# A new queue order, other bank assignments and row-wise normalisation in layer 0 of a two-layer attention kernel

## The chip, the cores and the metric

One core of one Trainium2 chip. The metric is the device time of the whole program in microseconds, lower is better. Five engines work side by side, each through a queue of its own that is run strictly in order: TensorE (PE; its weight loads are shown apart as PEld), VectorE (DVE), ScalarE (ACT), GpSimd (POOL) and SyncE (SP, which issues the DMAs). They meet at semaphores alone.

## The reference, cut to what matters

The input x is 128 x 256 x 256. Each of two layers group-normalises x, runs attention along rows and adds the result to x. Layer 0, the one that is changed:

```python
x = (pair_rep - mu) * rsqrt(var + EPS) * ln_w + ln_b        # after a group norm
q, k, v = proj(wq), proj(wk), proj(wv)                      # 4 heads of 64 channels, 256 rows of 256
g = sigmoid(proj(wg_w) + wg_b)
scores = einsum('bhcij,bhcik->bhijk', q, k) * scale + bias[:, :, None, :, :]
a = softmax(scores, axis=-1)
o = g * einsum('bhijk,bhcik->bhcij', a, v)
return einsum('oc,bcij->boij', wrep_w, o) + wrep_b          # added to x
```

Products in float32 are kept exact enough by splitting an operand into a high and a low part and summing three matmuls (`matmul_split`, lines 124 to 126).

## The kernel before

It has three parts: a first pass over the image for statistics and biases (`first_pass`, until about 417 us), `layer0` (until about 2695 us) and `layer1`. The change touches `layer0` alone.

Layer 0 takes the 256 rows of the image in 128 **pairs** of rows. Each engine has a function `pair(t, k, has)` in which the steps of a round stand in the order of its queue; `k + 2` in it means that this step works on the pair two ahead. A loop runs 4 pairs per turn, with rounds before and after for filling and emptying. The orders are written out by hand; the tables `NORMALISED`, `SCORES`, `BIASED` and so on (class `Turns`) repeat the same orders as lists of (step, pairs ahead), from which each semaphore value is counted.

The steps of a pair, with the letters used below (r is the row in the pair, j the half of the heads or channels):

- POOL **normalise** (lines 743 to 769): six operations in a chain on both rows at once, 128x512: subtract the mean, times rstd, times ln_w, plus ln_b, write the high part, write the low part. `xf` has one buffer, `xn` two.
- PE **Q, K, G** (lines 808 to 867; two groups each, 3 matmuls of 512 columns) and **V** (two groups, 6 of 256 columns) on the full 128x128 array, called the full form; **O**, the output projection (6 of 512).
- PE **S**, the scores of row r and heads 2j, 2j+1 (line 890): 24 matmuls in 12 steps, in two halves of 64 rows (64x128).
- PE **T**, the transposes of the probabilities (line 919): 32 small ones in 16 rows of the trace, also 64x128.
- PE **AV**, attention times values (line 954): 128x64.
- DVE: biased (B, line 1108, adds the bias and takes the row maximum), inverse (I, 1116), the low parts of q, k (1121, 1127) and o (1149), half of the copies of T (1135), gated (1143), residual (1158), statistics of y (1170) and now and then a join of them (1185).
- ACT: exponentials (1018), the high parts of q, k and o (1026, 1032, 1038), v (1044), the gate (1050) and the other half of the copies of T (1058).
- POOL **divide** (D, line 741): probabilities times the inverse, 2 operations of 128x256 for each of 8 (row, head).

PSUM: S uses banks 2 to 5, T banks 6 and 7, and everything else, Q, K, G, V, AV and O, shares banks 0 and 1. Which of these groups writes which of the two is in the table `R_BANK`. A group may start when the group before it in the same bank has been read out: `queries`, `keys`, `values`, `gates`, `attend` and `project_out` hold one such wait each. Gate buffers are two deep, so `gates_out` of pair p waits for `gated` of pair p-2.

On SP, a round issues the load of a pair (x, ln_w, ln_b), the store of y and a second load of x for the residual. The load waits until line 760 has read the same one of two buffers (line 698).

Of the kernel before, what the change touches and what calls it, by code (L numbers as in the profile page):

```python
# [613 lines left out]
def layer0(nc, m, x, ln_w, ln_b, x1, stats, pair_bias):  # L614
# [6 lines left out]
    AHEAD = 4  # L621
# [4 lines left out]
    NORMALISED = Turns(PAIRS, [(3, 2), (4, 2), (5, 2), (0, 3), (1, 3), (2, 3)])  # L626
    DIVIDED = Turns(PAIRS, [((0, 2), 0), ((0, 0), 0), ((0, 1), 0), ((1, 0), 0), ((1, 3), 0), ((1, 2), 0), ((1, 1), 0), ((0, 3), 1)])
    QUERIES = Turns(PAIRS, [(1, 3), (0, 3)])
    KEYS = Turns(PAIRS, [(1, 3), (0, 4)])
    GATES = Turns(PAIRS, [(0, 2), (1, 3)])  # L630
    VALUES = Turns(PAIRS, [(1, 2), (0, 3)])
    SCORES = Turns(PAIRS, [((1, 1), 2), ((1, 0), 2), ((0, 1), 3), ((0, 0), 3)])
    TURNED = Turns(PAIRS, [((1, 1), 1), ((1, 0), 1), ((0, 1), 2), ((0, 0), 2)])
    ATTENDED = Turns(PAIRS, [(0, 1), (1, 1)])
    QUERIES_HIGH = Turns(PAIRS, [(0, 2), (1, 3)])
    KEYS_HIGH = Turns(PAIRS, [(0, 3), (1, 3)])
    GATES_OUT = Turns(PAIRS, [(1, 2), (0, 2)])
    VALUES_OUT = Turns(PAIRS, [(0, 2), (1, 2)])
    OUTPUT_HIGH = Turns(PAIRS, [(1, 0), (0, 1)])
    EXPS = Turns(PAIRS, [((1, 3), 1), ((1, 2), 1), ((0, 2), 2), ((0, 3), 2), ((0, 0), 2), ((0, 1), 2), ((1, 1), 2), ((1, 0), 2)])  # L640
    TURNED_OUT_ACT = Turns(PAIRS, [((0, 1), 1), ((0, 0), 1), ((1, 1), 1), ((1, 0), 1)])
    TURNED_OUT_DVE = Turns(PAIRS, [((1, 0), 1), ((0, 1), 2), ((0, 0), 2), ((1, 1), 2)])
    QUERIES_LOW = Turns(PAIRS, [(0, 3), (1, 4)])
    KEYS_LOW = Turns(PAIRS, [(0, 4), (1, 4)])
    BIASED = Turns(PAIRS, [((1, 1), 2), ((1, 3), 2), ((1, 0), 2), ((0, 2), 3), ((0, 3), 3), ((0, 0), 3), ((0, 1), 3), ((1, 2), 3)])
    INVERSES = Turns(PAIRS, [((0, 0), 2), ((1, 0), 2), ((0, 1), 2), ((1, 3), 2), ((1, 2), 2), ((1, 1), 2), ((0, 3), 3), ((0, 2), 3)])
    GATED = Turns(PAIRS, [(0, 1), (1, 1)])
    OUTPUT_LOW = Turns(PAIRS, [(0, 1), (1, 1)])
    R_BANK = {("AV", 0): 1, ("AV", 1): 0, ("G", 0): 0, ("G", 1): 0, ("K", 0): 1, ("K", 1): 0, ("Q", 0): 1, ("Q", 1): 1, ("V", 0): 1, ("V", 1): 1, "OUT": 0}
    with ExitStack() as ctx:  # L650
# [43 lines left out]
        def _(sp):  # L694
            def load(t, k):
                p, i = UNROLL * t + k, k % 2
                at = bass.ds(ROWS * p, ROWS)
                wait(sp, xn_step, NORMALISED.count(p - 2, 3))
# [29 lines left out]
            over_rows(sp, PAIRS, UNROLL, pair, ahead=4, behind=1, ends=2)  # L728
# [5 lines left out]
        def _(pool):  # L734
# [9 lines left out]
            def normalise(t, k, part):  # L744

                p, i = UNROLL * t + k, k % 2
                whole, high, low = xf[:], xn[0][:, k % 2], xn[1][:, k % 2]
                of_rows = lambda of: of.rearrange("p (r c) -> p r c", r=1).broadcast_to([P, ROWS, W])
                if part == 0:
                    pool.wait_ge(loaded[i], 48 * (UNROLL // 2 * t + k // 2 + 1))  # L750
                    wait(pool, xn_step, NORMALISED.count(p - 1, 5))
                    nc.gpsimd.tensor_tensor(whole, xt[:, i], of_rows(m.mean[:]), ALU.subtract).then_inc(xn_step, 1)
                    return
                pool.wait_ge(xn_step, NORMALISED.count(p, part - 1))
                if part == 1:
                    nc.gpsimd.tensor_tensor(whole, whole, of_rows(m.rstd[:]), ALU.mult).then_inc(xn_step, 1)
                elif part == 2:
                    nc.gpsimd.tensor_tensor(whole, whole, wt[:, k % 2], ALU.mult).then_inc(xn_step, 1)
                elif part == 3:
                    nc.gpsimd.tensor_tensor(whole, whole, bt[:, k % 2], ALU.add).then_inc(xn_step, 1)  # L760
                elif part == 4:
# [3 lines left out]
                    wait(pool, v_mm, VALUES.count(p - 2, 0, 1))  # L765
# [5 lines left out]
            def pair(t, k, has):  # L771
                if has(0):
                    divide(t, k, 0, 2)
                    divide(t, k, 0, 0)
                if has(2):
                    normalise(t, k + 2, 3)
                    normalise(t, k + 2, 4)
                if has(0):
                    divide(t, k, 0, 1)
                    divide(t, k, 1, 0)  # L780
                if has(2):
                    normalise(t, k + 2, 5)
# [15 lines left out]
        def _(pe):  # L798
# [6 lines left out]
            def queries(t, k, j):  # L805

                p = UNROLL * t + k
                pe.wait_ge(xn_step, NORMALISED.count(p, 5))
                if j == 0:
                    if exists(p - 2):  # L810
                        pe.wait_ge(o_ready, GATED.count(p - 2, 0))
                    elif exists(p - 1):
                        pe.wait_ge(v_ready, VALUES_OUT.count(p - 1, 1))
                    else:
                        pe.wait_ge(q_ready, QUERIES_LOW.count(p, 1))
                else:
                    pe.wait_ge(k_ready, KEYS_LOW.count(p, 0))
                both_rows(b_r[R_BANK["Q", j]], [w[:, 0, j] for w in m.wqk], k).then_inc(q_mm, 1)

            def keys(t, k, j):  # L820

                p = UNROLL * t + k
                pe.wait_ge(xn_step, NORMALISED.count(p, 5))
                if j == 0:
                    if exists(p - 1):
                        pe.wait_ge(v_ready, VALUES_OUT.count(p - 1, 0))
                    elif exists(p - 1):
                        pe.wait_ge(q_ready, QUERIES_LOW.count(p - 1, 0))
# [996 lines left out]
```

## Time and profile before

| | |
|---|---|
| time, median of 3 runs | 4595.77 us (4595.33 to 4597.5) |
| the profiled execution | 4594.25 us, its span 4592.4 us |
| busy over the span | PE 95%, PEld 74%, DVE 85%, ACT 81%, POOL 76% |
| stretch of layer 0 in steady state | about 500 to 2660 us |
| layer 1 in steady state | about 2800 to 4570 us |

The profile is of one execution. The start column of a timeline is in us from the span's start, the second number is the time from start to end of the row; matmuls are pipelined, so a row's duration is longer than the time until the next one may start, and the distance between two starts tells what a matmul takes from the engine.

### The profile page before, as it was taken

The numbers are of one execution on the slowest core, as the hardware profiler recorded it, in microseconds if no ns is written. First come the engines' busy times: TensorE is split into PE (matmuls) and PEld (weight loads), VectorE is DVE, ScalarE is ACT, GpSimd is POOL, SyncE is SP. The second block draws the span as 40 slices with busy tenths as digits, with TensorE's granted clock in tenths as the row PEclk, the third lists the DMA queues.
The fourth block names the chain that finished last, engine by engine and source line by source line (L and its number), as shares of the span: only waits on it lengthen the run. The fifth ranks groups of instructions, "written<-read, shape, count | busy, mean of one in ns | idle before, by whom it ended". The sixth has DMA issues, their size and how long they took to land. (4 is left out here: it accounts for less than half of the span.)

```text
span 4592.4 us, 163657 instructions
## 1 busy us (share of the span) xinstructions
PE 4361.3 (95%) x51255; PEld 3389.8 (74%) x51255; DVE 3907.3 (85%) x12844; ACT 3729.7 (81%) x11384; POOL 3507.4 (76%) x5286
## 2 busy tenths in 40 slices
PE   5557999999999999999999979999999999999998
PEld 1124777777777777777777758888888888888887
DVE  5443899999999999999999968888888888888887
ACT  2225898999899898999899868888888888888886
POOL 3443888888888888888888837777777777777776
PEclk8778999999999999999999989999999999999999
DMA  9997122222222222222222211111111111111111
GB/s 353 357 356 254 59 81 69 80 69 80 73 76 79 70 80 69 80 71 78 77 73 80 69 47 51 55 55 55 55 55 55 55 55 55 55 55 55 55 55 36
DMA packets 255931, 417.27 MB, mean 91 GB/s; under 512 B 20852, under 2 KB 158712, under 8 KB 243448
## 3 DMA queue, kind: packets, MB, share of 16 engines
q1 hardware_dynamic: 255736, 415.20, 26.5%
q8 instruction: 57, 0.93, 0.1%
q14 instruction: 138, 1.13, 0.1%
HBM read 342.77 MB, written 72.35 MB: 90 GB/s over the span
## 5 line engine op out<-in xcount | busy, mean ns | idle before, releaser
L1725 POOL TENSOR_SCALAR l_probs<-l_probs,l_inv 128x256 f32<-128x256 f32 x2048 | 949.3, 485 | 432.2 <-DVE l_inv L1626 432.2
L741 POOL TENSOR_SCALAR l_probs<-l_probs,l_inv 128x256 f32<-128x256 f32 x2048 | 1060.7, 537 | 264.1 <-DVE l_inv L1116 247.6
L1527 ACT ACTIVATE l_probs<-bank,l_neg_max 128x256 f32<-128x256 f32 x2048 | 945.7, 488 | 93.6 <-DVE l_neg_max L1620 93.3
L1018 ACT ACTIVATE l_probs<-l_probs,l_neg_max 128x256 f32<-128x256 f32 x2048 | 1011.0, 500 | 0.0
L1108 DVE CUSTOM_DVE_ANT_0 l_probs<-bank,bias 128x256 f32<-128x256 f32 x2048 | 751.5, 418 | 65.7 <-PE bank L890 60.3
L1636 DVE TENSOR_TENSOR l_probs_t<-bank,bias 128x512 f32<-128x512 f32 x1024 | 659.1, 686 | 71.7 <-PE bank L1447 66.8
L1620 DVE TENSOR_REDUCE l_neg_max<-bank 128x2 f32<-128x512 f32 x1024 | 660.6, 678 | 1.9 <-PE bank L1431 1.9
L954 PE MATMUL bank<-l_probs_t,l_v 128*64 128x256 f32 x4096 | 499.3, 386 | 0.8 <-ACT l_v L1044 0.8
L1527 ACT ACTIVATION_READ_ACCUMULATOR l_probs<-bank,l_neg_max 128x1 f32 x2048 | 449.9, 220 | 0.0
L954 PEld LDWEIGHTS bank<-l_probs_t,l_v 128*64 128x64 f32 x4096 | 272.0, 137 | 206.1 <-ACT l_probs_t L1058 70.5
L1018 ACT ACTIVATION_READ_ACCUMULATOR l_probs<-l_probs,l_neg_max 128x1 f32 x2048 | 392.8, 192 | 0.0
L1447 PEld LDWEIGHTS bank<-ident,l_probs 64*128 64x128 f32 x8192 | 293.4, 138 | 110.3 <-issue 60.0
L1447 PE MATMUL bank<-ident,l_probs 64*128 64x64 f32 x8192 | 363.4, 228 | 6.5 <-DVE l_probs_t L1636 5.6
L1135 DVE COPY l_probs_t<-bank 128x512 f32<-128x512 f32 x512 | 348.7, 681 | 11.3 <-PE bank L919 4.6
L919 PEld LDWEIGHTS bank<-ident,l_probs 64*128 64x128 f32 x8192 | 311.6, 139 | 57.5 <-issue 57.4
L919 PE MATMUL bank<-ident,l_probs 64*128 64x64 f32 x8192 | 344.6, 224 | 7.3 <-POOL l_probs L741 5.5
L890 PE MATMUL bank<-l_k_high,l_q_high 64*128 64x256 f32 x2048 | 342.8, 331 | 3.0 <-DVE l_k_low L1127 1.5
L890 PEld LDWEIGHTS bank<-l_k_high,l_q_high 64*128 64x128 f32 x2048 | 191.8, 184 | 191.6 <-issue 109.6
L1058 ACT ACTIVATE l_probs_t<-bank 128x512 f32<-128x512 f32 x512 | 303.6, 593 | 15.1 <-PE bank L919 6.7
L576 POOL TENSOR_TENSOR fp_ln_w<-fp_x,fp_ln_w 128x2048 f32<-128x2048 f32 x32 | 144.5, 4514 | 215.4 <-PE bank L465 215.4
L1626 DVE RECIPROCAL l_inv<-l_total 128x2 f32<-128x2 f32 x1024 | 148.8, 157 | 176.2 <-ACT l_probs L1527 153.8
L124 PE MATMUL bank<-l_xn_high,w_qk_high 128*128 128x256 f32 x1024 | 291.2, 284 | 2.5 <-ACT l_gate L1576 1.2
(207 smaller groups left out, 13454.4 us busy)
## 6 DMA issues: line engine op xcount, KB each, us to landing
fp_x<-in_x_dram SPq DMA_DIRECT2D x32, 1024.0 KB, 6.4
fp_ln_w<-in_L_conv_ln_w_dram SPq DMA_DIRECT2D x32, 1024.0 KB, 8.6
fp_ln_b<-in_L_conv_ln_b_dram SPq DMA_DIRECT2D x32, 1024.0 KB, 11.3
l_x<-in_x_dram SPq DMA_DIRECT2D x128, 256.0 KB, 3.1
l_ln_w<-in_L_conv_ln_w_dram SPq DMA_DIRECT2D x128, 256.0 KB, 3.4
l_ln_b<-in_L_conv_ln_b_dram SPq DMA_DIRECT2D x128, 256.0 KB, 4.0
l_x_again<-in_x_dram SPq DMA_DIRECT2D x128, 256.0 KB, 2.9
x<-l_y SPq DMA_DIRECT2D x128, 256.0 KB, 2.1
```

The lines of the kernel that those rows point to most:

```text
L741: last = nc.gpsimd.tensor_scalar(probs[:, r, h, c], probs[:, r, h, c], inv[:, r, h, c:c + 1], 1.0, ALU.mult, ALU.mult)
L890: last = nc.tensor.matmul(b_s[2 * chunk + j][:, c * W:(c + 1) * W], q[a][channels, k % 2, chunk, r, c * P:(c + 1) * P], kk_[b][channels, k ...
L919: last = nc.tensor.transpose(m.turned[:, half, at:at + HALF], probs[rows_of, r, h, qc, kc * P:(kc + 1) * P], m.ident[rows_of, rows_of])
L954: last = nc.tensor.matmul(b_r[R_BANK["AV", r]][D0 * j:D0 * (j + 1), chunk * W:(chunk + 1) * W], v[:, k % 2, r, kc, h * D0:(h + 1) * D0], p ...
L1018: last = nc.scalar.activation(probs[:, r, h, c], probs[:, r, h, c], ACT.Exp, bias=neg_max[:, r, h, c:c + 1], scale=-1.0, accum_out=total[: ...
L1108: last = nc.vector.tensor_tensor_reduce(out=probs[:, r, h, c], in0=b_s[h][:, c * W:(c + 1) * W], in1=m.bias0[:, c, h], scale=-1.0, scalar= ...
L1135: nc.vector.tensor_copy(of_half(probs_t[:, r, 2 * chunk:2 * chunk + 2]), m.turned[:, 1].rearrange("p (x j) -> p x j", j=HALF)).then_inc(t_ ...
L1447: last = nc.tensor.transpose(m.turned[:, half, at:at + HALF], probs[rows_of, h, qc, kc * P:(kc + 1) * P], m.ident[rows_of, rows_of])
L1527: last = nc.scalar.activation(probs[:, h, c], b_s[h % 4][:, c * W:(c + 1) * W], ACT.Exp, bias=neg_max[:, h, c:c + 1], accum_out=total[:, h ...
L1620: nc.vector.tensor_reduce(neg_max[:, h], b_s[h % 4][:].rearrange("p (a c) -> p a c", a=KC), AX.X, ALU.max, negate=True).then_inc(max_ready, 1)
L1636: nc.vector.tensor_tensor(of_half(probs_t[:, k % 2, heads]), m.turned[:, half].rearrange("p (x j) -> p x j", j=HALF), of_half(m.bias1[:, h ...
L1725: last = nc.gpsimd.tensor_scalar(probs[:, h, c], probs[:, h, c], inv[:, h, c:c + 1], 1.0, ALU.mult, ALU.mult)
```

## The change

- **Queue orders.** The order inside the round is new on PE, ACT, DVE and POOL, and pairs run at most 3 ahead (`AHEAD = 3` for 4).
- **Banks.** `R_BANK` is new: before, bank 0 had AV of row 1, both G, K1 and O, and bank 1 had AV of row 0, K0, both Q and both V. Now bank 0 has AV of row 1, K0, both Q and both V, and bank 1 has AV of row 0, both G, K1 and O. With the orders the waits for a bank change too.
- **Normalisation by row.** The six POOL operations run for each row by itself: twelve of 128x256, spread between the divisions. V of a row waits for that row alone.
- **Loads.** `load` stands in SP's queue seven pairs ahead, for four; the number of buffers (2) and the condition of the wait (line 760 done for pair p-2) are the same, so SP now waits for pair k+5 before it stores pair k.

The diff, cut to its core:

```diff
-    AHEAD = 4
+    AHEAD = 3
-    NORMALISED = Turns(PAIRS, [(3, 2), (4, 2), (5, 2), (0, 3), (1, 3), (2, 3)])
+    NORMALISED = Turns(PAIRS, [((1, 0), 3), ((0, 4), 2), ((0, 5), 2), ((0, 0), 3), ((1, 1), 3), ((0, 1), 3), ...
-    R_BANK = {("AV", 0): 1, ("AV", 1): 0, ("G", 0): 0, ("G", 1): 0, ("K", 0): 1, ("K", 1): 0, ("Q", 0): 1, ("Q", 1): 1, ("V", 0): 1, ("V", 1): 1, "OUT": 0}
+    R_BANK = {("AV", 0): 1, ("AV", 1): 0, ("G", 0): 1, ("G", 1): 1, ("K", 0): 0, ("K", 1): 1, ("Q", 0): 0, ("Q", 1): 0, ("V", 0): 0, ("V", 1): 0, "OUT": 1}
...
-                if has(4) and not (isinstance(t, int) and UNROLL * t + k + 4 < 2):
-                    load(t, k + 4)
+                if has(7) and not (isinstance(t, int) and UNROLL * t + k + 7 < 2):
+                    load(t, k + 7)
...
-            def normalise(t, k, part):
+            def normalise(t, k, r, part):
-                whole, high, low = xf[:], xn[0][:, k % 2], xn[1][:, k % 2]
+                whole, high, low = xf[:, r], xn[0][:, k % 2, r], xn[1][:, k % 2, r]
...
             def keys(t, k, j):
                 if j == 0:
                     if exists(p - 1):
-                        pe.wait_ge(v_ready, VALUES_OUT.count(p - 1, 0))
+                        pe.wait_ge(v_ready, VALUES_OUT.count(p - 1, 1))
...
                 else:
                     if exists(p - 1):
-                        pe.wait_ge(g_ready, GATES_OUT.count(p - 1, 0))
+                        pe.wait_ge(g_ready, GATES_OUT.count(p - 1, 1))
```

PE's round as the code has it, in order, with the pair in brackets:

- before: G0(+2) S11(+2) T11(+1) Q1(+3) K1(+3) S10(+2) T10(+1) V1(+2) O(0) AV0(+1) S01(+3) T01(+2) Q0(+3) AV1(+1) T00(+2) V0(+3) G1(+3) S00(+3) K0(+4)
- after: S00(+2) G0(+2) AV1(0) T00(+1) S01(+2) V1(+2) G1(+2) K0(+3) K1(+3) T11(+1) S11(+2) Q0(+3) AV0(+1) T10(+1) S10(+2) V0(+3) O(0) Q1(+3) T01(+2)

(S11 is S of row 1 and half 1, T likewise; the digit of V and AV is the row.)

**First place.** PE around the second AV of a round. In the kernel before, the transposes stand behind the scores or AV and ahead of a group of the full form (here V):

```order
L919 MATMUL bank6<-ident,l0_probs 128x64 x16
L124 MATMUL bank1<-l0_xn_high,wqk_high 128x512
L125 MATMUL bank1<-l0_xn_low,wqk_high 128x512
L126 MATMUL bank1<-l0_xn_high,wqk_low 128x512
L954 MATMUL bank0<-l0_probs_t,l0_v 64x256 x8
L919 MATMUL bank6<-ident,l0_probs 128x64 x16
L124 MATMUL bank1<-wv_t_high,l0_xn_high 128x256
```

In the changed kernel the scores follow each of the four T of a round (lines 924 and 895 are its numbers for 919 and 890):

```order
L124 MATMUL bank<-l_xn_high,wqk_high 128x512
L125 MATMUL bank<-l_xn_low,wqk_high 128x512
L126 MATMUL bank<-l_xn_high,wqk_low 128x512
L930 ISA
L933 REGISTER_ALU
L959 MATMUL bank<-l_probs_t,l_v 64x256 x8
L37 REGISTER_ALU
L924 MATMUL bank<-ident,l_probs 128x64 x16
L37 REGISTER_ALU
L895 MATMUL bank<-l_k_high,l_q_high 128x256 x2
```

What moved: S to T, three times in a round, has gone, and T to S, four times, has come.

**Second place.** PE behind V of row 1, with bank numbers. Before, O with its six matmuls in bank 0 stands between V and the next user of bank 1, which is AV:

```order
L125 MATMUL bank1<-wv_t_low,l0_xn_high 128x256
L126 MATMUL bank1<-wv_t_high,l0_xn_low 128x256
L124 MATMUL bank0<-l0_o_high,wrep_t_high 128x512
L125 MATMUL bank0<-l0_o_low,wrep_t_high 128x512
L126 MATMUL bank0<-l0_o_high,wrep_t_low 128x512
L124 MATMUL bank0<-l0_o_high,wrep_t_high 128x512
L125 MATMUL bank0<-l0_o_low,wrep_t_high 128x512
L126 MATMUL bank0<-l0_o_high,wrep_t_low 128x512
L954 MATMUL bank1<-l0_probs_t,l0_v 64x256 x8
```

After, G1 with three matmuls stands between V1 and K0, both in bank 0, and K0 with three between G1 and K1, both in bank 1:

```order
L126 MATMUL bank0<-wv_t_high,l0_xn_low 128x256
L124 MATMUL bank1<-l0_xn_high,wg_t_high 128x512
L125 MATMUL bank1<-l0_xn_low,wg_t_high 128x512
L126 MATMUL bank1<-l0_xn_high,wg_t_low 128x512
L830 ISA
L124 MATMUL bank0<-l0_xn_high,wqk_high 128x512
L125 MATMUL bank0<-l0_xn_low,wqk_high 128x512
L126 MATMUL bank0<-l0_xn_high,wqk_low 128x512
L124 MATMUL bank1<-l0_xn_high,wqk_high 128x512
L125 MATMUL bank1<-l0_xn_low,wqk_high 128x512
```

What moved: four groups of the full form now stand in a row, and two of them come back to a bank after one group.

**Third place.** POOL, a part of a round before and then the same part of the work after:

```order
L741 TENSOR_SCALAR l_probs<-l_probs,l_inv 128x256 x2
L37 REGISTER_ALU
L752 TENSOR_TENSOR l_xf<-l_x,mean 128x512
L754 ISA
L756 TENSOR_TENSOR l_xf<-l_xf,rstd 128x512
L738 REGISTER_ALU
L741 TENSOR_SCALAR l_probs<-l_probs,l_inv 128x256 x2
```

```order
L741 TENSOR_SCALAR l_probs<-l_probs,l_inv 128x256 x2
L37 REGISTER_ALU
L751 TENSOR_TENSOR l_xf<-l_x,mean 128x256
L753 ISA
L755 TENSOR_TENSOR l_xf<-l_xf,rstd 128x256
L738 REGISTER_ALU
L741 TENSOR_SCALAR l_probs<-l_probs,l_inv 128x256 x2
L753 REGISTER_ALU
L755 TENSOR_TENSOR l_xf<-l_xf,rstd 128x256
```

What moved: each normalising operation is halved, and its halves lie at different places among the divisions.

## Rows read from the trace of the kernel before

**Rows 1.** Busy time by stretch: us and instructions per engine, PEclk, DMA share, GB/s.

```profile
600.00:2100.00 1500.00, 1500.00 (x15437) 1114.48 (x15433) 1404.62 (x5313) 1353.25 (x3947) 1302.13 (x1887) 1.00 0.23 75
```

**Rows 2.** Timeline, PE, steady state of layer 0: start, us, engine, line, operation, out<-in.

```profile
1501.23 0.39 PE L124 MATMUL bank<-wv_t_high,l_xn_high 128*128 128x256 f32 x1
...
1502.04 0.39 PE L124 MATMUL bank<-l_o_high,wrep_t_high 128*128 128x512 f32 x1
...
1503.53 1.95 PE L954 MATMUL bank<-l_probs_t,l_v 128*64 128x256 f32 x16
1505.41 0.39 PE L890 MATMUL bank<-l_k_high,l_q_high 64*128 64x256 f32 x2
...
1506.23 0.66 PE L919 MATMUL bank<-ident,l_probs 64*128 64x64 f32 x16
1506.82 0.50 PE L124 MATMUL bank<-l_xn_high,wqk_high 128*128 128x512 f32 x1
1507.15 0.40 PE L125 MATMUL bank<-l_xn_low,wqk_high 128*128 128x512 f32 x1
...
1507.71 1.95 PE L954 MATMUL bank<-l_probs_t,l_v 128*64 128x256 f32 x16
1509.59 0.71 PE L919 MATMUL bank<-ident,l_probs 64*128 64x64 f32 x16
1510.23 0.38 PE L124 MATMUL bank<-wv_t_high,l_xn_high 128*128 128x256 f32 x1
...
1511.04 0.40 PE L124 MATMUL bank<-l_xn_high,wg_t_high 128*128 128x512 f32 x1
...
1511.83 0.39 PE L890 MATMUL bank<-l_k_high,l_q_high 64*128 64x256 f32 x2
...
1512.73 0.50 PE L124 MATMUL bank<-l_xn_high,wqk_high 128*128 128x512 f32 x1
...
1518.71 0.39 PE L124 MATMUL bank<-wv_t_high,l_xn_high 128*128 128x256 f32 x1
```

**Rows 3.** Timeline, PE, end of layer 0, its only T ahead of S.

```profile
2668.73 0.65 PE L919 MATMUL bank<-ident,l_probs 64*128 64x64 f32 x16
2669.20 0.36 PE L890 MATMUL bank<-l_k_high,l_q_high 64*128 64x256 f32 x2
...
2669.87 0.28 PE L890 MATMUL bank<-l_k_high,l_q_low 64*128 64x256 f32 x2
```

**Rows 4.** Timeline, PE, layer 1: transposes right behind queries of the full form.

```profile
3604.28 0.71 PE L1447 MATMUL bank<-ident,l_probs 64*128 64x64 f32 x16
3604.92 0.39 PE L1431 MATMUL bank<-l_k_high,l_q_high 32*128 32x256 f32 x4
```

**Rows 5.** Timeline, ACT: reading out V of row 1, then G1.

```profile
1502.24 0.60 ACT L1044 ACTIVATE l_v<-bank 128x512 f32<-128x512 f32 x1 [0.73 <-PE bank L126]
...
1511.93 0.69 ACT L1050 ACTIVATE l_gate<-bank,wg_b_half 128x512 f32<-128x512 f32 x1
```

**Rows 6.** Timeline, start of layer 0: S released by DVE's last B.

```profile
452.90 0.08 DVE L1108 DVE_READ_ACCUMULATOR2_ANT l_neg_max<- 128x1 f32 x1
...
453.03 0.19 PEld L890 LDWEIGHTS bank<-l_k_high,l_q_high 64*128 64x128 f32 x2 [1.68 <-DVE l_neg_max L1108]
```

**Rows 7.** Groups of POOL: line, op, shapes, count, busy us, mean ns, idle before.

```profile
L741 POOL TENSOR_SCALAR l_probs<-l_probs,l_inv 128x256 f32<-128x256 f32 x2048 | 1060.7, 537 | 264.1 <-DVE l_inv L1116 247.6 <-issue 1.0
...
L758 POOL TENSOR_TENSOR l_xf<-l_xf,l_ln_w 128x512 f32<-128x512 f32 x128 | 165.2, 1291 | 0.2
...
L576 POOL TENSOR_TENSOR fp_ln_w<-fp_x,fp_ln_w 128x2048 f32<-128x2048 f32 x32 | 144.5, 4514 | 215.4 <-PE bank L465 215.4
L767 POOL TENSOR_SCALAR l_xn_high<-l_xf 128x512 fp32r<-128x512 f32 x128 | 79.6, 622 | 44.9 <-POOL l_xf L760 44.9
```

**Rows 8.** Timeline, DVE: the low part of o, twice in a round.

```profile
1508.22 0.73 DVE L1149 TENSOR_TENSOR l_o_low<-l_o,l_o_high 128x512 fp32r<-128x512 f32 x1
...
1515.05 1.26 DVE L1149 TENSOR_TENSOR l_o_low<-l_o,l_o_high 128x512 fp32r<-128x512 f32 x1
```

More of the change, by code:

```diff
@@ L640, in layer0 @@
[L640 to L645, printed above, removed]
@@ L697, in load @@
                 at = bass.ds(ROWS * p, ROWS)
-                wait(sp, xn_step, NORMALISED.count(p - 2, 3))
+                wait(sp, xn_step, NORMALISED.count(p - 2, (0, 3), (1, 3)))
                 sp.dma_start(xt[:, i], x[:, at, :]).then_inc(loaded[i], 16)
@@ L727, in pair @@
                     load_again(t, k + 2)
-            over_rows(sp, PAIRS, UNROLL, pair, ahead=4, behind=1, ends=2)
+            over_rows(sp, PAIRS, UNROLL, pair, ahead=7, behind=1, ends=2)
             for i in range(BUFS):
@@ L764, in normalise @@
                     wait(pool, g_mm, GATES.count(p - 2, 0, 1))
-                    wait(pool, v_mm, VALUES.count(p - 2, 0, 1))
+                    wait(pool, v_mm, VALUES.count(p - 2, r))
                     pool.nop(nofuse=True)
@@ L851, in values @@
                 p = UNROLL * t + k
-                pe.wait_ge(xn_step, NORMALISED.count(p, 5))
+                pe.wait_ge(xn_step, NORMALISED.count(p, (r, 5)))
                 if r == 0:
@@ L933, in attend @@
                     elif exists(p + 1):
[L934 to L947 removed]
+                        pe.wait_ge(v_ready, VALUES_OUT.count(p + 1, 1))
                     elif exists(p - 1):
@@ L1189, in pair @@
                 if has(2):
-                    inverse(t, k + 2, 0, 0)
+                    biased(t, k + 2, 0, 2)
+                    biased(t, k + 2, 0, 1)
+                    biased(t, k + 2, 0, 0)
+                if has(3):
+                    keys_low(t, k + 3, 0)
+                    keys_low(t, k + 3, 1)
+                if has(1):
+                    transposed_out(t, k + 1, 1, 1)
+                if has(2):
+                    biased(t, k + 2, 1, 3)
+                    inverse(t, k + 2, 0, 2)
+                if has(0):
+                    output_low(t, k, 1)
+                if has(3):
+                    queries_low(t, k + 3, 0)
+                if has(2):
+                    biased(t, k + 2, 1, 2)
+                if has(1):
+                    gated(t, k + 1, 0)
+                if has(2):
+                    biased(t, k + 2, 1, 0)
+                    inverse(t, k + 2, 0, 3)
                     biased(t, k + 2, 1, 1)
-                    biased(t, k + 2, 1, 3)
-                    biased(t, k + 2, 1, 0)
                 if has(1):
                     transposed_out(t, k + 1, 1, 0)
+                if has(2):
+                    inverse(t, k + 2, 0, 0)
+                    inverse(t, k + 2, 0, 1)
                 if has(0):
                     residual(t, k)
-                if has(1):
-                    gated(t, k + 1, 0)
+                if has(3):
+                    queries_low(t, k + 3, 1)
+                if has(2):
+                    transposed_out(t, k + 2, 0, 1)
                 if has(0):
```

299 lines of the change are left out of this document (145 added, 154 removed).

## The prediction

> **What bounds the kernel now.** I read the busy times by stretch first. Between 600 and 2100 us, the steady part of layer 0, PE is busy all of the 1500 us at the full granted clock (1.00, the 2.4 GHz level), DVE 1405, ACT 1353, POOL 1302 [rows 1].  A busy PE need not be PE at its peak, so next I read its timeline, and there look at the distance between starts. V1, the V ahead of O, starts at 1501.23 and again at 1518.71: a round, one pair of rows, lasts **17.48 us** [rows 2], and 128 of them are 2237 us. Scaled to a round, DVE works 1405/1500 x 17.48 = 16.4 us, ACT 15.8, POOL 15.2. No PE row inside the round has idle time before it: PE never waits for another engine. So layer 0 changes by what PE's round takes, or by a wait that is put into it; the first pass and layer 1 are the same code.
>
> **What PE's round takes with the new order.** What a group takes depends on its neighbours. From differences of starts in [rows 2]:
> - Q ahead of AV and behind T: 1506.82 to 1507.71, 0.89. Its first matmul takes 0.33 (to 1507.15); G behind V and ahead of S takes 0.79 (1511.04 to 1511.83). A middle matmul of 512 columns takes 0.235, as O shows: 1502.04 to 1503.53 is 1.49 for six and a last step that is 0.09 longer. So coming into the full form from another costs 0.10, leaving it 0.09.
> - V behind T: 0.81 (1510.23 to 1511.04; also 1501.23 to 1502.04).
> - AV 1.88, whether S or T follows.
> - S ahead of T 0.82 (1505.41 to 1506.23), ahead of the full form 0.90 (1511.83 to 1512.73).
> - T behind S and ahead of the full form 0.59 (1506.23 to 1506.82); behind AV 0.64 (1509.59 to 1510.23), and behind the full form the same 0.64, in layer 1 [rows 4].
>
> The one thing that the steady round before does not have is T ahead of S, which comes four times in the new round. It stands once in the trace, at the end of the layer: T starts at 2668.73, S at 2669.20, so this T takes 0.47, 0.12 less than the 0.59; S then needs 0.67 to its last step (2669.87) [rows 3]. With the step out to the full form, 0.21 (0.12 and the 0.09 of leaving), an S between T and the full form takes 0.88, and a T between AV or the full form and S takes 0.64 - 0.12 = 0.52.
>
> The new round, group by group: four S of 0.88 (3.52); four T of 0.52 (2.08); two AV (3.76); G0 and Q0, each alone between S and AV, 0.89 each (1.78); V1 and V0 behind S 0.81 each (1.62); G1 and K0 inside the run V1 G1 K0 K1 0.70 each (1.40); K1 ahead of T 0.79; O inside V0 O Q1 1.40; Q1 ahead of T 0.79. The sum is 17.14. Unhindered, PE would gain 17.48 - 17.14 = **0.34 us a round**, 128 x 0.34 = 44 us. Bounds for the new neighbours: if T ahead of S cost a full step out and in like every change of form (0.12 and 0.02 more, four times), the gain is 0.56 smaller and turns into a loss of 0.22; if it were as free as S ahead of T (S shorter by 0.08), it is 0.32 larger. I take the row itself, as it is this very pair of groups.
>
> The Trainium skill says on this (TensorEngine Tiling (Array Packing), Key Properties) that changing the tiling mode, not just the tile, drains TensorE. The 0.10 and 0.09 of the rows agree with it. By that rule alone the twelve changes of form in a round become ten and T to S is free, as both are 64x128.
>
> **What the new bank assignment puts in.** K0 may start when ACT has read V1 out of bank 0, and only G1 lies between them. In the round before, O's 1.49 lay there. Count from the start of G1. ACT starts on V1 0.20 after the next group has started and takes 0.60 (1502.24 against 1502.04) [rows 5], so it ends at 0.80. A weight load of PE started 0.05 after what released it had ended (452.98 to 453.03) [rows 6]; I take 0.05. So K0's weights are loaded from 0.85. G1 takes 0.70, so K0 would have started at 0.70, with its weights loaded one matmul ahead. Now it starts 0.15 late, and its first matmul lasts 0.33 instead of 0.235: 0.25 lost. Then K1 waits for G1 to be read out of bank 1. G1 ends at 0.70, ACT starts 0.19 later and takes 0.69 (1511.93, with S at 1511.83 and 0.09 of that the leaving) [rows 2, 5]: ends at 1.58, released 1.63. K1 would start at 0.85 + 0.33 + 2 x 0.235 = 1.65 with weights loaded from 1.42. They load from 1.63, and its second matmul comes 0.33 after that: 0.08 lost. Together **0.33 us a round**, and the round is 17.14 + 0.33 = 17.47. ACT must be free at 0.20 for this: by its order it has finished the copy of T00 about 0.4 us before. If it is not, the loss grows by as much as it is late; below, the loss can be no less than zero, since the wait is in the code.
>
> **The other users of the two banks.** I laid PE's groups end to end and put each reader behind its group. AV1 to V1 (gated by DVE): AV1 ends at 3.65 of the round, gated starts 0.12 later, ends at 4.5, V1 is due at 5.05. G0 to G1: the ACT step waits for that same gated, ends at 5.2, G1 loads at 5.6. V0 to Q1: 0.3 to spare. AV0 to O: gated comes after the low part of o and a B in DVE's queue; 0.15 to 0.7 to spare. All others have over 0.5. I cost these at nothing; their cover is DVE being on time.
>
> **POOL.** It has 16 divide operations of 0.54 (0.51 with their overlap), ten halves of TENSOR_TENSOR and two of the write of the high part. A half of 256 columns is not in the trace. 512 columns take 1.29 and 2048 take 4.51, so 2.1 ns a column and 0.22 fixed: a half is 0.75, 0.72 with overlap. For the high part, between 0.31 (half of 0.62) and the 0.48 of a usual division, I take 0.40 [rows 7]. Sum: 8.2 + 7.2 + 0.8 = 16.2 us, for 15.2 before. That stays 1.3 under the round and hides beside PE. Upwards, if a half shrank only as much as TENSOR_SCALAR does from 512 to 256 columns (0.48 of 0.62), it would be 1.0, and POOL 18.8.
>
> **Loads, stores, SP.** The load's condition is unchanged; it is issued some 16 us before its data are used. The store of pair k now stands behind a wait that ends about 14 us later; y has four buffers, so nothing asks for it for 70 us. Cost nothing. The start: the first pair takes 11 TENSOR_TENSOR halves and two high parts instead of five and one before K0, about 8.6 for 7.0 us: +1.6 us, once. The filling and emptying rounds may differ by 3 us either way.
>
> **Sum.** Against the profiled execution, 4594.25 us: 128 x (17.47 - 17.48) = -1, start +1.6: 4595. The median of the runs lies 1.5 higher, so 4596 us.
>
> **The rivals.**
> - *Full gain.* ACT reads V1 and G1 out sooner than I count, or the two waits cost less than their late weight loads suggest. For it: 0.15 and 0.08 are small, and a matmul in hand can cover part. Against it: the 0.20 and 0.60 repeat in each round. All of it would give 4596 - 128 x 0.33 = 4554; half, 4575. Chance of a gain beyond 9 us by this 0.26.
> - *T to S free in steady state*, by the drain rule above: four S are 0.08 shorter, the round 17.15, the time 4596 - 128 x 0.32 = 4555. Against it the one pair of rows. Chance 0.04. What the rule needs, S at 0.80 and not 0.88, can be read off the changed trace.
> - *Slower: DVE is late for gated.* DVE's low part of o takes 0.73 or, when it meets POOL on the memory both read, 1.26 [rows 8]. If both are the long one, or a join of statistics lies ahead, gated of AV0 passes its 0.15 and O starts late; the same for AV1, from 0.35 on, and then V1 and, by the gate buffers, G1 too. Each 0.1 us a round is 13 us; a collision more (0.53 less the 0.3 to spare) gives 0.2, 4622. For it: DVE is at 16.4 of 17.5. Chance 0.25.
> - *Slower: POOL becomes the bound* if a half costs 1.0: (18.8 - 17.47) x 128 = +170, 4766. Decides from a half of 0.87 on. Chance 0.05.
> - *Forecast*, gain and waits cancel within 9 us (0.07 us a round): chance 0.40.
>
> **How the numbers follow.** A measurement of this kernel tells 0.2%, 9 us, from no change. Faster 0.26 + 0.04 = 0.30, same 0.40, slower 0.25 + 0.05 = 0.30. The range leaves out POOL as the bound, T to S free and the full gain near 4554 (about 0.1): 4566 to 4640. The forecast alone is 4587 to 4605.
>
> **What would show it.** The distance between two V1 starts: 17.47. T to S at 0.47, S 0.88. K0's first matmul 0.85 after G1's start, for 0.70, with a weight load released by ACT's line for v (1050 in the changed file); K1 by the gate. POOL halves of 0.75 and 16.2 us a round. Wrong would be the forecast if PE waits ahead of V1, O or G1 too, or if K0 starts on time.

## The result, and the profile after

| | before | after |
|---|---|---|
| median of 6 runs each, us | 4595.55 (4590.33 to 4598.92) | 4611.47 (4609.14 to 4615.73) |
| ratio, 95% interval | | 1.004 [1.003, 1.005] |
| profiled execution, us (span) | 4594.25 (4592.4) | 4612.69 (4610.9) |

The change costs 16 us, 0.35%. That lies in the range, but outside the 0.2% within which the likeliest case, "gain and waits cancel", had put it.

The busy times by stretch, answering to [rows 1] (the columns are those of that group):

```profile
600.00:2100.00 1500.00, 1491.87 (x15304) 1077.63 (x15305) 1333.29 (x5267) 1333.53 (x3913) 1349.22 (x2382) 1.00 0.22 75
```

PE has gaps now, 8 us in 1500. DVE works 71 us less than before, though no step of it was taken away: about 12 of them come from rounds that are 0.8% longer, so that fewer fit into the stretch, and 39 are traced in e7; the rest stays open. POOL works 47 us more. The stretch of the PE timeline where the bank waits were expected, for [rows 2]:

```profile
1503.28 0.39 PE L124 MATMUL bank<-wv_t_high,l_xn_high 128*128 128x256 f32 x1
...
1504.09 0.40 PE L124 MATMUL bank<-l_xn_high,wg_t_high 128*128 128x512 f32 x1
1504.33 0.40 PE L125 MATMUL bank<-l_xn_low,wg_t_high 128*128 128x512 f32 x1
1504.56 0.39 PE L126 MATMUL bank<-l_xn_high,wg_t_low 128*128 128x512 f32 x1
1505.03 0.47 PE L124 MATMUL bank<-l_xn_high,wqk_high 128*128 128x512 f32 x1
1505.35 0.40 PE L125 MATMUL bank<-l_xn_low,wqk_high 128*128 128x512 f32 x1
...
1505.82 0.47 PE L124 MATMUL bank<-l_xn_high,wqk_high 128*128 128x512 f32 x1
1506.13 0.39 PE L125 MATMUL bank<-l_xn_low,wqk_high 128*128 128x512 f32 x1
...
1506.69 0.71 PE L924 MATMUL bank<-ident,l_probs 64*128 64x64 f32 x16
1507.21 0.36 PE L895 MATMUL bank<-l_k_high,l_q_high 64*128 64x256 f32 x2
1507.41 0.28 PE L895 MATMUL bank<-l_k_low,l_q_high 64*128 64x256 f32 x2
...
1508.10 0.50 PE L124 MATMUL bank<-l_xn_high,wqk_high 128*128 128x512 f32 x1
```

V 0.81, T ahead of S 0.52 (1506.69 to 1507.21) and S 0.89 (to 1508.10) are as forecast. K0 starts 0.94 after G1 (forecast 0.85), K1 0.79 later, and K1 lasts 0.87 to T. Who lets K0 go shows in ACT's timeline (v is line 1050, the gate 1056) and in the weight loads:

```profile
1504.29 0.60 ACT L1050 ACTIVATE l_v<-bank 128x512 f32<-128x512 f32 x1 [0.34 <-PE bank L126]
1504.99 0.69 ACT L1056 ACTIVATE l_gate<-bank,wg_b_half 128x512 f32<-128x512 f32 x1
```

```profile
1505.00 0.19 PEld L124 LDWEIGHTS bank<-l_xn_high,wqk_high 128*128 128x128 f32 x1 [0.49 <-issue]
1505.79 0.19 PEld L124 LDWEIGHTS bank<-l_xn_high,wqk_high 128*128 128x128 f32 x1 [0.26 <-POOL l_xf L757]
```

The copy of V1 ends at 1504.89 and K0's weights load at 1505.00, 0.11 later; the tanh ends at 1505.68 and K1's load at 1505.79, again 0.11. The releaser in the second bracket, POOL, is an inference from the last event seen; K1 reads the normalised input, and the last part of that before it was written by 1500.51.

Most rounds take 17.57 us from O to O. But every fourth takes 17.85 (17.80 to 17.86). The excess lies at one place, between T01 and S00, here 0.78 apart instead of 0.52:

```profile
1391.38 0.40 PE L126 MATMUL bank<-l_xn_high,wqk_low 128*128 128x512 f32 x1
1391.70 0.71 PE L924 MATMUL bank<-ident,l_probs 64*128 64x64 f32 x16
1392.48 0.39 PE L895 MATMUL bank<-l_k_high,l_q_high 64*128 64x256 f32 x2
```

There PE's loop over four pairs ends: the trace has its branch at 1391.82, 0.12 after T01's first row, for 0.21 us, then register operations and S00's waits, until S00's first weight load at 1392.45, 0.63 after the branch began. The 16 rows of T01 last only 0.5. In the kernel before the branch stands among S00's rows, and every fourth round is 17.49 like the rest (up to 17.55 where statistics are joined).

**The ledger** between the profiled executions, 18.5 us of span: from O of pair 0 to O of pair 120 19.4, of which 0.08 a round is 9.6, the branch 29 x 0.27 = 7.8 and the rounds in which the loops begin 1.8 (one of 21.59 before; 21.90 and 19.14 after); ahead of it 0.9 (the first subtraction 2.8 earlier, from there to O of pair 0 3.7 more); from there to the end of the last AV 8.2 less; and layer 1 6.4 more (1898.5 to 1904.9), in code that the change doesn't touch. In the other runs that last stretch took 1899 to 1902 us, so some 3 to 4 of the 6.4 are scatter; the rest stays open.

In the rounds in which the loops begin, two things add up in the kernel before: PE's first branch takes 3.46 us (at 546.38, for 0.21 in the later rounds), which leaves PE idle for 2.37, and behind that the granted clock averages 0.66 from 550 to 555. PE works at the 1.2 GHz level for a part of that (matmuls of 512 columns start 0.43 apart, from 553.94 to 554.37, for 0.23), which is about the rest of the 4.1. In the changed kernel PE's first branch takes 0.31, but POOL stands still for 3.40 behind its own, and later one operation of DVE takes 3.99:

```profile
535.58 3.99 DVE L1158 TENSOR_TENSOR l_o_low<-l_o,l_o_high 128x512 fp32r<-128x512 f32 x1
```

PE is idle for 1.92 and 1.78 after them, and the clock averages 0.66 from 540 to 545. Why these pauses differ from kernel to kernel is not shown.

POOL's groups, for [rows 7] (columns as there):

```profile
L741 POOL TENSOR_SCALAR l_probs<-l_probs,l_inv 128x256 f32<-128x256 f32 x2048 | 1050.8, 527 | 243.9 <-DVE l_inv L1125 242.6
...
L759 POOL TENSOR_TENSOR l_xf<-l_xf,l_ln_b 128x256 f32<-128x256 f32 x256 | 189.9, 742 | 0.0
...
L751 POOL TENSOR_TENSOR l_xf<-l_x,mean 128x256 f32<-128x256 f32 x256 | 189.2, 739 | 64.4 <-DMA l_ln_b<-in_L_conv_ln_b_dram 60.7 <-issue 3.4
...
L766 POOL TENSOR_SCALAR l_xn_high<-l_xf 128x256 fp32r<-128x256 f32 x256 | 105.2, 411 | 3.7 <-PE bank L126 3.3 <-POOL l_xf L759 0.3
```

A half takes 0.74 and the high part 0.41 (forecast 0.75 and 0.40), and POOL works 1349.22/1500 x 17.64 = 15.9 us a round (forecast 16.2). And DVE's low part of o, for [rows 8], both of one round and the group's mean:

```profile
1500.22 0.84 DVE L1158 TENSOR_TENSOR l_o_low<-l_o,l_o_high 128x512 fp32r<-128x512 f32 x1
...
1509.47 0.67 DVE L1158 TENSOR_TENSOR l_o_low<-l_o,l_o_high 128x512 fp32r<-128x512 f32 x1
...
L1158 DVE TENSOR_TENSOR l_o_low<-l_o,l_o_high 128x512 fp32r<-128x512 f32 x256 | 193.6, 756 | 0.3 <-ACT l_o_high L1044 0.2
```

### The profile page after: what moved, and what is told of

It is laid out like the page before. It is cut to its first block and busy times, and to the rows that moved or that the text cites. A ratio compares the mean times of both kernels' runs of the same rounds, so it can differ in the third digit from the quotient of the medians.

```text
span 4610.9 us, 165680 instructions
## 1 busy us (share of the span) xinstructions
PE 4369.3 (95%) x51255; PEld 3350.9 (73%) x51255; DVE 3822.7 (83%) x12844; ACT 3717.4 (81%) x11384; POOL 3594.9 (78%) x6054
## 5 line engine op out<-in xcount | busy, mean ns | idle before, releaser
L924 PEld LDWEIGHTS bank<-ident,l_probs 64*128 64x128 f32 x8192 | 293.5, 138 | 196.7 <-issue 196.7
L1458 PEld LDWEIGHTS bank<-ident,l_probs 64*128 64x128 f32 x8192 | 293.8, 138 | 109.9 <-issue 59.6
L1458 PE MATMUL bank<-ident,l_probs 64*128 64x64 f32 x8192 | 363.8, 229 | 6.2 <-DVE l_probs_t L1647 5.3
L924 PE MATMUL bank<-ident,l_probs 64*128 64x64 f32 x8192 | 363.5, 229 | 4.6 <-POOL l_probs L741 4.2
L895 PE MATMUL bank<-l_k_high,l_q_high 64*128 64x256 f32 x2048 | 332.1, 320 | 1.7 <-issue 0.2
L125 PE MATMUL bank<-l_xn_low,w_qk_high 128*128 128x256 f32 x1024 | 290.8, 284 | 0.0
```

Of the source, the lines that this page charges most:

```text
L125: nc.tensor.matmul(out, lh, rl, start=False, stop=False)
L924: last = nc.tensor.transpose(m.turned[:, half, at:at + HALF], probs[rows_of, r, h, qc, kc * P:(kc + 1) * P], m.ident[rows_of, rows_of])
L1458: last = nc.tensor.transpose(m.turned[:, half, at:at + HALF], probs[rows_of, h, qc, kc * P:(kc + 1) * P], m.ident[rows_of, rows_of])
```

## The experiments

"Mean round" is the time from the O of pair 20 to the O of pair 100, divided by 80. Ratios are to the kernel before, with their 95% interval.

| run | us, median | ratio | mean round |
|---|---|---|---|
| before | 4595.55 | | 17.49 |
| after | 4611.47 | 1.004 [1.003, 1.005] | 17.64 |
| e1 cut behind Q1 | 4607.37 | 1.0028 [1.0016, 1.004] | 17.57 |
| e2 before, cut behind T11 | 4595.2 | 0.9998 [0.999, 1.0007] | 17.49 |
| e3 short reads | 4568.66 | 0.9942 [0.9928, 0.9956] | 17.25 |
| e4 T11 between | 4602.88 | 1.0018 [1.0009, 1.0027] | 17.59 |
| e5 G1 in T's bank | 4596.36 | 1.0008 [0.9999, 1.0017] | 17.49 |
| e6 the same, cut behind Q1 | 4590.35 | 0.9995 [0.9986, 1.0004] | 17.44 |
| e7 normalisation whole | 4606.44 | 1.0032 [1.002, 1.0044] | 17.64 |
| e8 loads four ahead | 5545.57 | 1.2077 [1.2058, 1.2095] | 25.24 |
| e9 e6 with G0's tanh by rows | 4556.11 | 0.9916 [0.9902, 0.993] | 17.18 |
| e10 short V0, one run | 4609.71 | | 17.63 |
| e11 before, loads seven ahead | 4594.37 | 0.9997 [0.9987, 1.0007] | 17.49 |

### e3: what do the two bank waits cost?

```diff
 def values_out(t, k, r):
+    if r == 1 and not (isinstance(p, int) and p < 2):
+        activation(v[:, k % 2, r, 0, 0:64], b_r[...][:, 0:64], ACT.Copy)...; return
 def gates_out(t, k, j):
+    if j == 1 and not (isinstance(p, int) and p < 2):
+        activation(gate[:, k % 2, j, 0, 0:64], b_r[...][:, 0:64], ACT.Tanh, ...)...; return
```

> The changed kernel with ACT's copy of V1 and its tanh of G1 cut to 64 of 512 columns from the third pair on (the rest of v and gate is left as it is, so that part of the computation is left out). The copy then takes about 0.25 us for 0.60, so bank 0 is free about 0.35 sooner and bank 1 too. Theory (the round is 17.57 because K0 starts 0.24 late and K1's weights wait for the gate): K0 starts 0.70 after G1 and the round is 17.57 less 0.42, about 17.15, every fourth 17.4: 4611 - 54 = 4557. Rival (DVE's queue or POOL holds PE as soon as the bank waits are gone): a wait appears ahead of V1, O or G1 and the round stays above 17.35, 4583 or more.

```profile
1366.65 0.40 PE L124 MATMUL bank<-l_xn_high,wg_t_high 128*128 128x512 f32 x1
...
1367.35 0.39 PE L124 MATMUL bank<-l_xn_high,wqk_high 128*128 128x512 f32 x1
...
1368.04 0.44 PE L124 MATMUL bank<-l_xn_high,wqk_high 128*128 128x512 f32 x1
```

These are G1, K0 and K1 in PE's timeline: K0 now starts 0.70 after G1, K1 0.69 after that. The round is 17.19, every fourth 17.42, and the time 43 us under the changed kernel (expected 54). So the two waits cost 17.57 - 17.19 = 0.38 a round, and without them the new order gains 0.30 over the old, about as forecast (0.34). K1 is still held a little: its weights load at 1367.97, 0.10 behind the shortened tanh, and its first matmul takes 0.28 for 0.235, so the full price of the waits is nearer 0.42. The rounds give 49 of the expected 54 us; O of pair 0 comes 4.5 later in this run than in the changed kernel. Nothing else of DVE or POOL is close enough behind to hold PE at 17.35.

### e1, e2, e10: the branch

e1 is the changed kernel, e2 the one before, each with the same sequence of work and another cut; e10 shortens the copy for which Q1 waits.

```diff
 # e1, PE's pair(); TURNED turned round to match
+    if has(1): transposes(t, k + 1, 0, 1)      # at the head
     if has(2): scores(t, k + 2, 0, 0) ...
-    if has(2): transposes(t, k + 2, 0, 1)      # at the end
 # e2, the kernel before; GATES, SCORES, TURNED to match
-    gates(t, k + 2, 0); scores(t, k + 2, 1, 1); transposes(t, k + 1, 1, 1)   # at the head
+    gates(t, k + 3, 0); scores(t, k + 3, 1, 1); transposes(t, k + 2, 1, 1)   # at the end
 # e10, the changed kernel, values_out
+    if r == 0 and not (isinstance(p, int) and p < 2):
+        activation(v[:, k % 2, r, 0, 0:64], b_r[...][:, 0:64], ACT.Copy)...; return
```

> The changed kernel, with the four-pair loop of PE cut in another place: the transposes T01 stand at the head of a round instead of at its end, so the loop's branch falls between Q1 and T01 and no longer between T01 and S00. The sequence of instructions is the same. In the changed kernel three rounds of four take 17.57 us and the fourth 17.85, with 0.26 between T01 and S00 in excess. Theory (a branch behind matmuls of 0.03 us is not hidden, behind ones of 0.23 it is): all rounds 17.57, 31 x 0.28 = 9 us less than the changed kernel, 4603. Rival (the fourth round is longer by something else that comes every fourth round, such as DVE's or POOL's own branch): the fourth round stays at 17.85 and the time at 4611.

> The kernel before, with the loop's cut of PE moved the other way: G0, S11 and T11 stand at the end of a round instead of at its head, so the branch falls behind T11 and ahead of Q1. The sequence of instructions is the same. Theory (the branch costs where short matmuls stand ahead of it): every fourth round 17.75 for 17.49, 31 x 0.26 = 8 us more than before, 4604. Rival (the place of the branch costs nothing): 17.49 in all rounds, 4595.

> The changed kernel with ACT's copy of V0 cut to 64 of 512 columns from the third pair on (the rest of v is left as it is, so that part of the computation is left out). Q1 waits for this copy in bank 0, and PE's sequencer cannot run ahead past a wait. Theory (the fourth round is 0.28 longer because the sequencer is let go at the end of V0's copy, some 1.97 us of dispatching before S00, of which the branch is 0.3, while PE has only 1.7 us of work left): with the copy 0.35 shorter the sequencer has more than it needs, and the fourth round falls to 17.57 to 17.60 although the branch stands where it stood. Rival (a branch between T and S costs 0.26 by itself): it stays at 17.83.

In e1 all rounds are 17.57 or 17.58: from O(20) to O(100) it needs 5.1 us less than the changed kernel, 20 x 0.26. The median falls by 4, the rest being lost in a start that was 6 us later in its profiled execution. So the 0.28 is the branch. But e2 refutes the simple form "a branch behind short matmuls isn't hidden". It has one behind T11, and loses nothing:

```profile
1460.62 0.28 PE L890 MATMUL bank<-l_k_high,l_q_low 64*128 64x256 f32 x2
1460.74 0.66 PE L919 MATMUL bank<-ident,l_probs 64*128 64x64 f32 x16
1461.33 0.50 PE L124 MATMUL bank<-l_xn_high,wqk_high 128*128 128x512 f32 x1
```

There the branch runs at 1460.50, 0.24 *before* T's first row, behind the rows of an S; in the changed kernel it ran 0.12 *after* T's first row, behind Q1. So the sequencer's lead differs. I blamed the wait for V0's copy ahead of Q1 for that, and e10 refutes it too: with the copy cut from 0.60 to 0.22 us Q1's wait was passed 0.54 into O instead of 0.92, and T01 to S00 is still 0.77 (1392.38 to 1393.15), the fourth round 17.85.

```profile
1392.38 0.71 PE L924 MATMUL bank<-ident,l_probs 64*128 64x64 f32 x16
1393.15 0.39 PE L895 MATMUL bank<-l_k_high,l_q_high 64*128 64x256 f32 x2
```

What is shown: placed between T01 and S00 the branch costs 0.23 to 0.29 us a pass, between Q1 and T01 nothing, and behind an S and a T nothing. Why the sequencer is through with T01's instructions only 0.02 after T01's first row has started, whenever Q1 precedes it, stays open. The Trainium skill puts the depth of TensorE's queue at 64 instructions and calls it "complicated with tiling" (Advanced Engine Details and Errata, Engine Queue Depths); a lead that differs between a full form and a 64x128 group ahead is in keeping with that, but no run here measured a depth.

### e4, e5, e6, e9: versions without the waits

```diff
 # e4, PE's pair()
     gates(t, k + 2, 1)
+    transposes(t, k + 1, 1, 1)
     keys(t, k + 3, 0); keys(t, k + 3, 1)
-    transposes(t, k + 1, 1, 1)
 # e5: G1 goes to the bank that ACT's half of T uses
-    R_BANK = {AV0: 1, AV1: 0, G0: 1, G1: 1, K0: 0, K1: 1, Q: 0, V: 0, OUT: 1}
+    R_BANK = {AV0: 0, AV1: 1, G0: 0,        K0: 1, K1: 0, Q: 1, V0: 1, V1: 0, OUT: 0}
 # gates j == 1: waits for ACT's copy of T00, writes m.turned[:, 0]; T11 also waits for its tanh
 # keys 0: waits for gated (p - 3, 1); keys 1: v (p - 1, 1); values 1: gate (p, 0)
 # e6 = e5 with the cut of e1.  e9 = e6 and in gates_out:
+    if j == 0:
+        for r in range(ROWS):
+            wait(act, o_ready, GATED.count(p - 2, r))
+            activation(gate[:, k % 2, j, r], b_r[...][:, r * W:(r + 1) * W], ACT.Tanh, ...)
```

> The changed kernel with PE's T11 moved between G1 and K0 (V1 G1 T11 K0 K1 S11 for V1 G1 K0 K1 T11 S11); nothing else is changed. Theory: T11 fills the time in which ACT reads V1 and G1, so K0 starts on time and K1 too (0.42 back); but two changes of form come in: G1 0.79 for 0.70, K0 0.80 for 0.70, T11 about 0.62 for 0.52, S11 0.90 for 0.88, 0.31 in all. Round 17.46, every fourth 17.74: 14 us less than the changed kernel, 4597. Rival (what holds K0 is not the reading of the banks but comes with K0 itself, such as its normalised input from POOL): K0 waits all the same, and the round is 17.57 plus 0.3: 17.9, 4650.

> The changed kernel with G1 written to the bank into which T writes the half that ACT copies, which ACT has just read out (copy of T00) and needs again only at T11. Banks 0 and 1 then go round the ten other groups: G0 AV1 V1 K0 K1 Q0 AV0 V0 O Q1. K0 follows AV1 in its bank and K1 follows V1, with G1 and K0 between; nothing is left out and no order is changed. Theory (the only price of the new order is the two bank waits): K0 starts 0.70 after G1, T11 is due 2.1 after G1's start and the gate is read at 1.6; the round is 17.19 as in the run with short reads, every fourth 17.43: 127 x 0.38 = 48 us less than the changed kernel, 4563. Rival (with full-length reads DVE or ACT comes late, or G1 now waits for the copy of T00 and T11 for the gate): PE waits ahead of G1 or T11 and half of the gain or more is lost, 4587 or above.

> The same with the loop's cut between Q1 and T01, as in the first run. Theory: the fourth round falls to 17.19 too, 31 x 0.24 = 7 us less: 4556, 0.9% under the kernel before. Rival (start and end, which vary by some us with where the code lies, eat it): no less than the kernel with the cut unmoved.

> The kernel with G1 in T's bank and the cut moved, and G0's tanh done row by row: the half of row 0 waits only for row 0 of the pair before last, which is gated long before, and only the half of row 1 waits for the gated that follows AV1. In the run with G1 in T's bank K0 came on time, but V1 started 0.26 to 0.40 late, 0.11 after the tanh of G0 had ended. Theory: only about 0.4 of tanh for 0.69 is left behind that gated, V1 comes at most 0.1 late, the round falls from 17.44 to about 17.25: 127 x 0.19 = 24 us less than the kernel it is made from, 4566. Rival (V1 is held by POOL's low part of xn, which the list of waits names, or DVE slips again): V1 stays late and the time at 4590.

**e4**: the round is 17.49 (expected 17.46), the fourth 17.75, and the eight rounds in which statistics are joined, four times, take 17.63: T11 comes 0.15 late there, which the changed kernel, with T11 later, does not show. That the joins cause it is inferred from the rounds in which it happens. 4603, not 4597.

**e5** brought only a third of the expected gain, 15 us for 48. K0 came on time, but V1 no longer did:

```profile
1375.09 0.35 PE L124 MATMUL bank<-wv_t_high,l_xn_high 128*128 128x256 f32 x1 [0.34 <-ACT l_gate L1021]
```

```profile
1374.26 0.69 ACT L1021 ACTIVATE l_gate<-bank,wg_b_half 128x512 f32<-128x512 f32 x1 [0.51 <-DVE l_o L1117]
```

```profile
1373.39 0.69 DVE L1117 SCALAR_TENSOR_TENSOR l_o<-l_gate,bank 128x512 f32<-128x512 f32 x1 [0.88 <-PE bank L929]
```

From the last to the first: AV1 is gated until 1374.08, only then may ACT overwrite the gate buffer, the tanh of G0 ends at 1374.95, and V1, now behind G0 in bank 0, starts 0.14 later and 0.40 after its turn. It is the chain over the gate buffers that the prediction named for G1; the new bank assignment put V1 at its end. e6 takes another 6 us off with the cut.

**e9** cuts that chain: the tanh of row 0 doesn't wait for this gated, and only a half is left behind it. V1 stands 0.05 late, K0 and K1 are on time, and no idle time is left in PE's round of 17.16 to 17.20:

```profile
1361.21 0.94 ACT L1022 ACTIVATE l_gate<-bank,wg_b_half 128x256 f32<-128x256 f32 x2
```

```profile
1362.29 0.36 PE L124 MATMUL bank<-wv_t_high,l_xn_high 128*128 128x256 f32 x1
...
1363.05 0.39 PE L124 MATMUL bank<-l_xn_high,wg_t_high 128*128 128x512 f32 x1
...
1363.74 0.39 PE L124 MATMUL bank<-l_xn_high,wqk_high 128*128 128x512 f32 x1
...
1364.44 0.40 PE L124 MATMUL bank<-l_xn_high,wqk_high 128*128 128x512 f32 x1
...
1365.23 0.71 PE L906 MATMUL bank<-ident,l_probs 64*128 64x64 f32 x16
```

4556 us (expected 4566, with rounds of 17.25), 0.84% under the kernel before and 1.2% under the changed one, with all the work in it. The forecast for a round free of waits was 17.14.

### e7, e8, e11: normalisation and loads

```diff
 # e7: six operations on both rows in the places of the twelve
-    NORMALISED = Turns(PAIRS, [((1, 0), 3), ((0, 4), 2), ((0, 5), 2), ...])
+    NORMALISED = Turns(PAIRS, [(4, 2), (5, 2), (0, 3), (1, 3), (2, 3), (3, 3)])
 # e8, the changed kernel (e11 is the kernel before with the opposite edit)
-    if has(7) ...: load(t, k + 7)
+    if has(4) ...: load(t, k + 4)
```

> The changed kernel with the normalisation on both rows at once again, six operations of 128x512 for twelve of 128x256, in the same places of POOL's order. Theory (POOL's work hides beside PE): the round stays 17.57 and 17.85; POOL works about 1.0 us a round less; 4610, up to 2 us less than the changed kernel at the start. Rival (a block of 1.29 in front of a divide makes T late; splitting was needed): a wait of PE's T for POOL or DVE, and 0.1 us a round or more, 4624.

> The changed kernel with the loads issued four pairs ahead instead of seven in SP's order; the condition of the load is the same. Theory of the prediction (a load's place in SP's queue costs nothing): 4611 and rounds of 17.57. Rival (the load now stands behind the wait for y of an earlier pair, and POOL, which starts on a pair's first subtraction at the head of its round, gets its data late): POOL waits for the load, T or K0 come late, and the round grows by up to 1 us, 4740.

> The kernel before with one part of the change: the loads are issued seven pairs ahead instead of four in SP's order, the condition of a load as before. The changed kernel with four ahead took 950 us more than with seven, since POOL's first subtraction stands at the head of its round there. Theory: in the kernel before, POOL subtracts late in its round and never waits for a load, so the round stays 17.49 and the time 4594, and this part by itself is worth nothing. Rival (loads that start earlier take memory from the operations beside them, or the stores behind them come late): rounds above 17.5, 4600 or more.

**e7** leaves the rounds at 17.57 and 17.85; the time differs from the changed kernel's by less than the intervals. Row by row, the change buys PE nothing. It does cost POOL 79 us in the stretch from 600 to 2100 (1270.20 whole) and save DVE 39 (1372.41 whole). Where DVE's low part of o meets a whole operation of POOL, it takes 1.39:

```profile
1513.17 1.39 DVE L1151 TENSOR_TENSOR l_o_low<-l_o,l_o_high 128x512 fp32r<-128x512 f32 x1
```

Between 600 and 2500 us this step takes 0.67 at the least in e7 and in the changed kernel, up to 1.42 in e7, beside operations of 1.29, and up to 0.87 in the changed kernel, beside halves of 0.74, and the mean over the layer is 962 ns whole and 756 in halves. The Trainium skill (SBUF — State Buffer, Who interferes with whom) says that a DVE instruction with two SBUF inputs contends with a GpSimd instruction that reads SBUF, and these rows agree with it. How long one such collision can last is not settled by them: the single row of 3.99 us at 535.58, shown above, is longer than any operation of POOL beside it, and stays unexplained.

**e8** shows what the seven is for. In POOL's timeline:

```profile
1509.65 0.72 POOL L751 TENSOR_TENSOR l_xf<-l_x,mean 128x256 f32<-128x256 f32 x1 [7.24 <-DMA l_ln_b<-in_L_conv_ln_b_dram]
```

```profile
1503.66 0.35 SPq L712 DMA_DIRECT2D x<-l_y  x1
...
1505.76 0.38 SPq L701 DMA_DIRECT2D l_ln_b<-in_L_conv_ln_b_dram  x1
```

The load of the pair that POOL needs next stands in SP's queue behind the store of y. The store waits for O, O for T, T for POOL, and POOL's first subtraction, at the head of its round, for the load: a ring that takes 25.2 us. PE idles in it and its granted clock averages 0.87 over that stretch (1.00 in the changed kernel). The expectation's rival had allowed 1 us a round for this; it is 7.6. In the kernel before POOL subtracts late in its round and waits for no load between 600 and 2500 us, and e11 shows that seven ahead is worth nothing there.

## Why the prediction missed by 16 us, point by point

- **PE bounds, and its order sets the round**: right. T ahead of S 0.52, S 0.88, V 0.81, O 1.40 and AV 1.88 all came as taken from the one pair of rows at the layer's end. The round without waits was 17.14 by the sum, 17.19 in e3 and 17.16 in e9.
- **The bank waits**: right in mechanism and place, mis-sized. ACT was on time (v from 0.20 to 0.80 after G1's start, the tanh to 1.59), and the late first matmuls last as forecast (0.32 and 0.31). The failed step is "a weight load of PE started 0.05 after what released it", taken from a DVE row: behind ACT it is 0.11 both times. The sum also let K0 start with its weight load, and the matmul follows 0.03 behind. So K0 starts at 0.94 for 0.85, K1's second matmul at 2.04 for 1.96 and T11 at 2.60 for 2.52: 0.08 of the 0.10 by which the round is longer (17.57 for 17.47); the other 0.02 is rounding spread over the other groups. 0.10 x 128 = 13 us.
- **The loop's end in PE's queue**: missed altogether. The prediction moved groups about without asking between which two the branch comes to stand. 0.27 x 30 = 8 us, shown by the rounds of e1.
- **Slower by DVE being late for gated**: did not happen in the changed kernel; V1, O and G1 start on time. Its low part of o got shorter instead. The same chain did bite in e5, and joins of statistics in e4.
- **T to S free in steady state**: no. The sentence of the Trainium skill (TensorEngine Tiling (Array Packing), Key Properties) is that a change of tiling mode drains TensorE; that a step without such a change would be free was concluded from it, and the trace doesn't bear that out. S behind T takes 0.88, not 0.80, and its first step 0.20 (1507.21 to 1507.41) where a later one takes 0.12, although both groups are 64x128.
- **Full gain**: no; both waits are real, 0.38 or a little more by e3.
- **POOL**: sizes right (0.74, 0.41), hidden, and e7 confirms that the split changes nothing for PE.
- **Loads "cost nothing"**: right for the change as made, and e8 shows a cover that the prediction did not name: the new place of the first subtraction needs the earlier load.
- **Filling and emptying**: the first subtraction to the first K takes 8.8 us for 7.5 before, close to the 1.6 forecast; O of pair 0 comes 3.7 later after that subtraction than before, and the emptying is 8.2 shorter, where 3 either way was allowed.
- **The 16 us are a net number**: 13 for the bank waits, 8 for the branch and 2 for the rounds in which the loops begin, less 8 by the shorter emptying, which no term of the forecast had. Without that last piece of luck the miss would be 23 or so. By the forecast's own split the result is "slower", which had a chance of 0.30, but neither of the two reasons named for it (DVE late for gated, POOL as the bound) came true.

## What to carry to other kernels

Where groups share two banks, count reader's start, read and release against the group between, and price the release from a row of the very engine that reads; a bank of another purpose that is idle just then (here T's) can take the odd group out of the ring. When work is put in another order, look where the loop's end falls and what the sequencer must do behind it, and cut the loop where long instructions lie ahead of it. A split that gains nothing by itself can still shorten a neighbour's collisions, and a prefetch distance belongs to the place of its first reader in the round.

## What the runs showed of the hardware that was not expected

- Release of a PE weight load behind ACT: 0.11 us in three places (K0, K1, and V1 in e5), behind DVE 0.05.
- A compare-and-branch of PE inside the loop lasts 0.21 to 0.24 us, and in the changed kernel 0.63 passed from its start to the next weight load, with one register operation and two waits in between.
- How far PE's sequencer is ahead depends on what is queued: the branch ran 0.12 after T's first row behind a full-form group, 0.24 before it behind an S.
- The beginning of the loops cost 4.1 us in one round of the profiled kernel before, 2.3 in e11 and nothing in e2, whose work per round is the same, and 5.9 in the changed one. PE's first branch took 3.46 us in the kernel before, 3.10 in e11, 0.41 in e2 and 0.31 in the changed one. The kernel before and e11 leave PE idle almost as long (2.4 and 2.0), but behind it the granted clock fell in the first alone (0.66 from 550 to 555, 1.00 in e11), and that is most of the difference between 4.1 and 2.3.
- TENSOR_TENSOR on POOL, 128x256: 0.74 us, for 1.29 at 512 columns.
